# A gated recurrence on eight cores: -rh_hi on VectorE, a narrow fourth product, block steps ten apart

## The chip, the cores and the metric

The kernel runs on the eight cores of one Trainium2 chip, each with 16 of the 128 sequences. The cores don't exchange anything. The time is the device time of the slowest core in microseconds; the median of several executions is given. A profile shows one execution on its slowest core.

## What is computed

A gated recurrent layer runs over 64 time steps, with 128 sequences and 256 features, and its result is added to its input:

```python
def step(h, xs):
    xzt, xrt, xht = xs                      # x @ W_z, x @ W_r, x @ W of this time step
    z = jax.nn.sigmoid(xzt + h @ U_z + vz)  # vz, vr, vh: cond @ C + b, the same for all steps
    r = jax.nn.sigmoid(xrt + h @ U_r + vr)
    hh = jnp.tanh(xht + r * h @ U + vh)
    h_new = (1.0 - z) * h + z * hh
    return (h_new, h_new)
...
x = x + outputs of all 64 steps
```

A step needs the h of the step before it, so the 64 steps are one chain.

## The kernel before

**Layout.** The 256 features lie as two halves (k or m, NC = 2) of 128 partitions, and the 16 sequences as columns (B = 16). A state is thus 128x32. Sums of a step lie in PSUM banks `pre`, one for each gate (R, Z, H) and each of two parities of chunks of 16 steps. ScalarE seeds a bank with the constant part, and TensorE adds the projections of x a few products a step (`project`, L400), ahead of the chunk that needs them.

**Two parts of every number.** A product with U is made from a high part and a low part in 16 bits: u_hi, u_lo, and `h_hi`, `h_lo` (or `rh_hi`, `rh_lo` for r*h). The high parts are **estimates** from gates that lack the low terms: `r_guess`, `hh_guess`, `z_guess`. The low part then holds the difference between the exact value and the estimate, so that the sum is right whatever the estimate was. `rh_lo` is r*h - `rh_hi`, made by one scan over interleaved pairs (`low_of_rh`, L714): the pairs of `rh_terms` hold r in column 0 and -`rh_hi` in column 1.

**The loop, t = 1 to 62.** TensorE's order (L487): the four products u_hi x `rh_hi` for the estimate of hh (`times_u_framed`, L369), low terms of z, some projections, u_lo x `rh_hi`, u_hi x `rh_lo`, then, when `h_hi` is there, the four products of the next `r_guess` (`times_u_guess`, L392), the high terms of z and r for the next step, and the low terms of r. ScalarE's order (L597): r, `hh_guess`, z, copies (seeds, x_hi), z_state, hh (L629), `r_guess`, `z_guess`, and -`rh_hi` of the next step (`take_minus_rh_hi`, L541). VectorE's order (L761): the scan of `rh_lo`, `q_guess`, `minus_s`, `h_hi`, a piece of the low part of x or half an output, `s_less_hi`, the scan of `h_lo`, q, `rh_hi` of the next step (L792), `h_all` (L794), the output (x + h) of the step (L737), and `minus_s_guess` = (1-z_guess)h with its sign turned (L806). Most instructions of VectorE go through the helper `combine` (L706), so they share a line and are told apart by tiles: `frames<-r_guess,frames` is `rh_hi`, `frames<-q_guess,...` is `h_hi`, `terms<-minus_s,frames` is `s_less_hi`, `h_wide<-q,minus_s` is `h_all`. Every engine works its list in order, and semaphores tie them.

**Widened products.** A matmul streams 16 columns that matter. In `times_u_framed` and `times_u_guess` the moving operand is taken from a frame with 32 columns of zeros beside it, 48 columns in all (`beside`, L159); the zeros add nothing to the neighbours' sums.

**Block steps.** Steps in BLOCK_STEPS (L279) leave out the output and `minus_s_guess`; the step after one waits for the exact `minus_s` instead of the estimate. An output that is left out is made in a later step, together with that step's own. In steps of HALVED_BEFORE (L287) an output is made in two halves, one in its own step and one in the next. DONE (L291) lists which outputs are complete after each count of `y_ready`, for the stores on the queue of SyncE (L335).

Of the kernel before, what the change touches and what calls it, by code (L numbers as in the profile page):

```python
# [23 lines left out]
ALU = mybir.AluOpType  # L24
# [9 lines left out]
NC = 2  # L34
R, Z, H = 0, 1, 2
# [32 lines left out]
def gated_recurrence(nc, x, small, u_all, w_all, c_all, out):  # L68
# [4 lines left out]
    with ExitStack() as ctx:  # L73
# [6 lines left out]
        def sem(name):  # L80
            return ctx.enter_context(nc.semaphore(name))
# [84 lines left out]
        def sums_beside(t, g, m):  # L166
            return beside(pre[t // CHUNK % 2][g][:].rearrange("p t m b -> p (t m b)"), (t % CHUNK * NC + m) * B)
# [6 lines left out]
        def guess_beside(t, m):  # L174
            return beside(r_guess_half, (t % (2 * GROUP) * NC + m) * B)
# [43 lines left out]
        hh_summed = sem("hh_summed")  # L219
        r_guess_summed = sem("r_guess_summed")  # L220
        hh_guess_summed = sem("hh_guess_summed")
        r_ready = sem("r_ready")

        terms_ready = sem("terms_ready")
        r_guess_ready = sem("r_guess_ready")
# [2 lines left out]

        gates_ready = sem("gates_ready")
        z_guess_summed, z_guess_ready = sem("z_guess_summed"), sem("z_guess_ready")  # L230
        rh_hi_ready, minus_rh_hi_ready, rh_lo_ready = sem("rh_hi_ready"), sem("minus_rh_hi_ready"), sem("rh_lo_ready")
        s_made = sem("s_made")
        z_state_ready = sem("z_state_ready")
        h_made, h_lo_ready = sem("h_made"), sem("h_lo_ready")
# [1 line left out]
        def z_count(t):  # L236

            return 2 * t if t in (1, T - 1) else 2 * t + 1
# [37 lines left out]

        BLOCK_STEPS = range(3, T - 2, 11)  # L279
        X_LO_PIECES = {}  # L280
        x_steps = iter(range(2 * CHUNK, T))
        for t, n in [(t, 1 + (t in (26, 27))) for t in (*range(6, 14), *range(15, 23), *range(26, 34), *range(37, 43))]:
            start = next(x_steps)
            X_LO_PIECES[t] = (start, n)
            if n == 2:
                next(x_steps)
        HALVED_BEFORE = {44, 45, *range(50, 58)}  # L287
        X_LO_COUNTS = (1, 2) + tuple(sum(start // CHUNK == c for start, _ in X_LO_PIECES.values())
                                                  for c in (2, 3))

        DONE = []  # L291
        for t in range(1, T - 1):
            if t in HALVED_BEFORE:
                DONE.append(t)
            if t not in BLOCK_STEPS and t + 1 not in HALVED_BEFORE:
                DONE.append(t + 1)
# [63 lines left out]
        def _(pe):  # L360
# [5 lines left out]
                                              start=False, stop=last and k == NC - 1, skip_group_check=True)  # L366
                return mm

            def times_u_framed(t, g, weights, name):  # L369
                for k in range(NC):  # L370
                    for m in range(NC):
                        out_wide, part = sums_beside(t, g, m)
                        mm = nc.tensor.matmul(out_wide, weights[:, g, k, m * P:(m + 1) * P], framed[name][:, k, part],  # L373
                                              start=False, stop=False, skip_group_check=True)
                return mm
# [16 lines left out]
            def times_u_guess(t, name):  # L392
                for k in range(NC):
                    for m in range(NC):
                        out_wide, part = guess_beside(t, m)
                        mm = nc.tensor.matmul(out_wide, u_hi[:, R, k, m * P:(m + 1) * P], framed[name][:, k, part],  # L396
                                              start=False, stop=False, skip_group_check=True)
                return mm
# [88 lines left out]
            for t in range(1, T - 1):  # L487
                todo, products = FILLERS.get(t, (0, []))

                pe.wait_ge(rh_hi_ready, t)  # L490
                times_u_framed(t, H, u_hi, "rh_hi").then_inc(hh_guess_summed, 1)
                if 1 < t:

                    pe.wait_ge(z_guess_ready, t - 1)
                    times_u_h_lo(t, Z).then_inc(z_summed, 1)
                project(todo, products[:-1])

                pe.wait_ge(gates_ready, hh_guess_count(t))
                times_u_framed(t, H, u_lo, "rh_hi")
                pe.wait_ge(rh_lo_ready, t)  # L500
                times_u(t, H, u_hi, rh_lo, last=True).then_inc(hh_summed, 1)
                project(todo, products[-1:])
                if t > T - CHUNK:

                    zeros(FREE_LAST)
                elif t % CHUNK == 0:

                    zeros((t // CHUNK + 1) % 2 * 3 + Z)

                pe.wait_ge(h_made, h_hi_count(t))  # L510
                if t == 1 or t % GROUP == GROUP - 2:
                    pe.wait_ge(r_guess_seeded, min(1 + (t + 2) // GROUP, T // GROUP))
                times_u_guess(t + 1, "h_hi").then_inc(r_guess_summed, 1)
                times_u_framed(t + 1, Z, u_hi, "h_hi")
                times_u_framed(t + 1, Z, u_lo, "h_hi").then_inc(z_guess_summed, 1)
                times_u_framed(t + 1, R, u_hi, "h_hi")
                times_u_framed(t + 1, R, u_lo, "h_hi")
                pe.wait_ge(h_lo_ready, t + 1)
                times_u(t + 1, R, u_hi, h_lo, last=True).then_inc(r_summed, 1)
# [10 lines left out]
        def _(act):  # L530
# [9 lines left out]

            def take_minus_rh_hi(t):  # L541
                act.wait_ge(rh_hi_ready, t)
                nc.scalar.activation(minus_rh_hi, rh_hi, ACT.Identity, scale=-1.0).then_inc(minus_rh_hi_ready, 1)  # L543

            def seed(c, g, start=0, n=CHUNK):

                read = (c - 1) * CHUNK
                if read > 0:
                    ready, count = ((r_ready, read - 1), (gates_ready, z_count(read - 1)),
                                    (terms_ready, terms_count(read - 1)))[g]  # L550
                    act.wait_ge(ready, count)
                nc.scalar.copy(pre[c % 2][g][:, start:start + n].rearrange("p t m b -> p t (m b)"),
                               v[:, g].rearrange("p m b -> p (m b)").unsqueeze(1).to_broadcast(
                                   [P, n, NC * B])).then_inc(seeded[g], 1)
# [42 lines left out]
            for t in range(T):  # L597
                c, at = divmod(t, CHUNK)
                if t:

                    act.wait_ge(r_summed, t)
                    nc.scalar.activation(r, sums(t, R), ACT.Sigmoid, scale=back_r).then_inc(r_ready, 1)  # L602

                if 1 < t < T - 1:
                    estimate_hh(t)
# [25 lines left out]
                if 0 < t < T - 1:  # L631
                    act.wait_ge(r_guess_summed, t)
                    nc.scalar.activation(r_guess[:].rearrange("p m b -> p (m b)"), guess_sums(t + 1), ACT.Sigmoid,  # L633
                                         scale=back_r).then_inc(r_guess_ready, 1)
                    if t + 1 < T - 1:
                        act.wait_ge(z_guess_summed, t)
                        nc.scalar.activation(z_guess[:], sums(t + 1, Z), ACT.Sigmoid,
                                             scale=back_z).then_inc(z_guess_ready, 1)
                    take_minus_rh_hi(t + 1)

        @block.vector
        def _(dve):
# [69 lines left out]
                return nc.vector.tensor_tensor_scan(row, flat(factors), flat(terms), 0.0, ALU.mult, ALU.add)  # L712

            def low_of_rh(t):  # L714

                if t == 1:
                    dve.wait_ge(minus_rh_hi_ready, 1)
                else:
                    dve.wait_ge(r_ready, t)
                if t - 1 in BLOCK_STEPS:  # L720
                    dve.wait_ge(h_made, h_count(t - 1))
                scan(rh_row[:].rearrange("p k b two -> p (k b two)"), h_wide[:, t - 1], rh_terms[:]
                     ).then_inc(rh_lo_ready, 1)
# [19 lines left out]
                                        ALU.subtract).then_inc(x_lo_ready[start // CHUNK], 1)  # L743

            dve.wait_ge(x_hi_ready, part_count(1))
            for start in (0, HALF):
                low_of_x(CHUNK + start, HALF)

            dve.wait_ge(gates_ready, z_count(0))
            dve.wait_ge(terms_ready, terms_count(0))  # L750
            z_times(h_hi[:], hh).then_inc(h_made, 1)
            z_times(h_all[:, 0], hh).then_inc(h_made, 1)
# [1 line left out]
            combine(h_lo, h_all[:, 0], h_hi[:], ALU.subtract).then_inc(h_lo_ready, 1)  # L754
            low_of_u(H)

            dve.wait_ge(r_ready, 1)
            combine(rh_hi[:], h_all[:, 0], r, ALU.mult).then_inc(rh_hi_ready, 1)

            pending = 0  # L760
            for t in range(1, T - 1):  # L761
# [8 lines left out]
                else:  # L770
# [3 lines left out]
                combine(h_hi[:], q_guess[:], minus_s[:] if exact else minus_s_guess[:], ALU.subtract  # L774
                        ).then_inc(h_made, 1)

                if t in HALVED_BEFORE:
                    output(slice(pending, t), slice(1, NC)).then_inc(y_ready, 1)
                    pending = t
                if t in X_LO_PIECES:  # L780
                    if X_LO_PIECES[t][0] % CHUNK == 0:
                        dve.wait_ge(x_hi_ready, part_count(X_LO_PIECES[t][0] // CHUNK))
                    low_of_x(*X_LO_PIECES[t])

                dve.wait_ge(h_made, h_hi_count(t))
                combine(s_less_hi, minus_s[:], h_hi[:], ALU.subtract, scale=-1.0).then_inc(terms_ready, 1)
# [7 lines left out]
                combine(h_all[:, t], q[:], minus_s[:], ALU.subtract).then_inc(h_made, 1)  # L794

                if t not in BLOCK_STEPS:
                    dve.wait_ge(h_made, h_count(t))
                    if t + 1 in HALVED_BEFORE:
                        output(slice(pending, t + 1), slice(0, 1))
                    else:  # L800
                        output(slice(pending, t + 1)).then_inc(y_ready, 1)
                        pending = t + 1
# [54 lines left out]
```

## Time and profile before

| | us |
|---|---|
| median of 3 executions | 140.25 (139.84 to 141.2) |
| the profiled execution | 140.19 |
| its span, first to last instruction, slowest core | 138.4 |
| spans of the eight cores | 136.3 to 138.4 |
| VectorE busy | 116.9 of the span |
| ScalarE busy | 101.1 of the span |

The profile gives for each engine its instructions with their start and duration. Four products of one kind are printed as one row (x4): the start of the first and the time to the end of the last. Ends of matmuls are modelled. The first 22 us load and prepare the weights; the loop fills nearly all of the rest.

### The profile page before, as it was taken

The page shows a single profiled execution, that of the slowest core. Times are in us where ns is not written, and L with a number is a line of the kernel's source. Part 1 is how long each engine was busy: PE and PEld are TensorE (multiplying, and loading weights), DVE is VectorE, ACT ScalarE, POOL GpSimd, SP SyncE. Part 2 cuts the span into 40 slices and gives each one's busy share as a digit, 9 for nine tenths or more (in the row PEclk, how much of TensorE's full clock was granted, in tenths as well). Part 3 has the DMA queues.
Part 4 walks back from the last instruction along what each step waited for, and adds up shares of the span by engine and source line. Part 5 has one row for each costly group of instructions (what it writes and reads, how often), then busy time and mean ns, then how long its engine had stood idle before and what let it go on. Part 6 is the DMA issues. An engine that isn't in the chain of part 4 may idle for free.

```text
span 138.3 us, 6824 instructions; the slowest of 8 cores (136.3 to 138.4 us)
## 1 busy us (share of the span) xinstructions
PE 128.2 (93%) x2721; PEld 106.5 (77%) x2721; DVE 116.9 (84%) x739; ACT 101.1 (73%) x545; POOL 5.7 (4%) x12
## 2 busy tenths in 40 slices
PE   7749999999999999999999999999999888889881
PEld 2249897878888878888788888888888677777771
DVE  0462847989999899999899999899999899998993
ACT  3022944888787888888888888887878888878771
POOL 8005200000000000000000000000000000000000
PEclk9975579999999999999999999999999999999999
DMA  4979400000000020000000020000000020000100
GB/s 116 163 188 367 157 0 5 5 5 5 0 5 5 2 79 4 5 5 0 7 5 0 5 83 2 5 0 5 5 0 7 7 76 5 0 5 7 57 5 19
DMA packets 2911, 4.90 MB, mean 35 GB/s; under 512 B 704, under 2 KB 832, under 8 KB 2880
## 3 DMA queue, kind: packets, MB, share of 16 engines
q1 hardware_dynamic: 2880, 4.48, 11.6%
q8 instruction: 21, 0.34, 1.0%
q14 instruction: 10, 0.08, 0.2%
HBM read 3.43 MB, written 1.05 MB: 32 GB/s over the span
## 4 chain that ended last, share of the span: by engine, by line
DVE 77%; PE 10%; DMA 5%; issue 3%; ACT 2%; SPq 1%
DVE row L712 13%; DVE frames L706 13%; DVE rh_row L712 11%; DVE y_sb L734 8%; DVE terms L706 7%; DVE q_guess L706 5%; DMA c_raw<-c 5%; DVE minus_s L726 5%; DVE h_wide L706 5%; PE pre L418 4%; DVE minus_s_guess L726 4%; DVE q L706 4%; PE hh_ps L437 3%; DVE x_lo L742 2%; ACT rh_terms L543 1%
## 5 line engine op out<-in xcount | busy, mean ns | idle before, releaser
L373 PE MATMUL pre<-frames,u_lo 128*128 128x48 f16 x756 | 46.0, 184 | 3.4 <-ACT hh_guess L539 3.4
L373 PE MATMUL pre<-frames,u_hi 128*128 128x48 f16 x756 | 46.0, 184 | 0.2 <-DVE frames L706 0.2
L373 PEld LDWEIGHTS pre<-frames,u_lo 128*128 128x128 f16 x756 | 32.0, 96 | 11.1 <-ACT hh_guess L539 10.0
L373 PEld LDWEIGHTS pre<-frames,u_hi 128*128 128x128 f16 x756 | 32.0, 96 | 4.5 <-DVE frames L706 0.3
L712 DVE TENSOR_TENSOR_SCAN rh_row<-h_wide,rh_terms 128x64 f16<-128x64 f32 x63 | 18.4, 292 | 2.0 <-ACT rh_terms L602 1.7
L712 DVE TENSOR_TENSOR_SCAN row<-factors,terms 128x64 f16<-128x64 f32 x62 | 18.1, 292 | 2.1
L633 ACT ACTIVATE r_guess<-r_ps 128x32 f32<-128x32 f32 x62 | 12.3, 198 | 10.0 <-PE r_ps L396 4.1
L543 ACT ACTIVATE rh_terms<-frames 128x32 f32<-128x32 f16 x63 | 14.6, 232 | 3.8 <-DVE frames L706 0.3
L629 ACT ACTIVATE terms<-pre 128x32 f32<-128x32 f32 x64 | 12.8, 200 | 6.2 <-PE pre L418 1.2
L396 PE MATMUL r_ps<-frames,u_hi 128*128 128x48 f16 x248 | 16.8, 186 | 0.0
L365 PE MATMUL pre<-rh_row,u_hi 128*128 128x16 f16 x252 | 16.2, 172 | 0.3 <-DVE rh_row L712 0.3
L365 PE MATMUL pre<-row,u_hi 128*128 128x16 f16 x252 | 16.3, 173 | 0.0
L386 PE MATMUL pre<-row,u_hi 128*128 128x48 f16 (+1 forms) x252 | 15.4, 179 | 0.0
L626 ACT ACTIVATE factors<-z 128x32 f32<-128x32 f32 x62 | 14.3, 231 | 0.9
L418 PE MATMUL pre<-x_hi,w_hi 128*128 128x256 f32 x48 | 14.8, 365 | 0.0
L396 PEld LDWEIGHTS r_ps<-frames,u_hi 128*128 128x128 f16 x248 | 10.3, 96 | 5.7 <-DVE frames L706 1.6
L418 PE MATMUL pre<-x_lo,w_hi 128*128 128x256 f32 x48 | 14.2, 350 | 0.0
L734 DVE SCALAR_TENSOR_TENSOR y_sb<-h_wide,x_sb 128x32 f32<-128x32 f32 (+2 forms) x66 | 12.5, 190 | 1.9
L418 PE MATMUL pre<-x_hi,w_lo 128*128 128x256 f32 x48 | 14.1, 346 | 0.0
L429 PE MATMUL pre<-const-float32-0.0 128*128 128x512 f16 x32 | 13.1, 485 | 0.8 <-PEq L849 0.8
L539 ACT ACTIVATE hh_guess<-pre 128x32 f32<-128x32 f32 x62 | 12.3, 198 | 0.9
L602 ACT ACTIVATE rh_terms<-pre 128x32 f32<-128x32 f32 x63 | 11.6, 183 | 1.6 <-PE pre L365 1.6
(65 smaller groups left out, 231.0 us busy)
## 6 DMA issues: line engine op xcount, KB each, us to landing
x_sb<-x_t SPq DMA_DIRECT2D x4, 256.0 KB, 8.1
u_raw<-u SPq DMA_DIRECT2D x3, 256.0 KB, 3.5
c_raw<-c SPq DMA_DIRECT2D x3, 256.0 KB, 6.6
w_raw<-w SPq DMA_DIRECT2D x3, 256.0 KB, 8.0
out<-y_sb SPq DMA_DIRECT2D x3, 256.0 KB, 2.4
out<-y_sb SPq DMA_DIRECT2D x1, 192.0 KB, 1.9
out<-y_sb SPq DMA_DIRECT2D x1, 48.0 KB, 1.6
small_sb<-small SPq DMA_DIRECT2D x1, 19.0 KB, 4.9
```

The costliest lines, as they stand in the source:

```text
L365: mm = nc.tensor.matmul(sums(t, g)[:, m], weights[:, g, k, m * P:(m + 1) * P], moving[:, k], start=False, stop=last and k == NC - 1, skip_ ...
L373: mm = nc.tensor.matmul(out_wide, weights[:, g, k, m * P:(m + 1) * P], framed[name][:, k, part], start=False, stop=False, skip_group_check ...
L386: mm = nc.tensor.matmul(bank[:, at - before:at + B + behind], u_hi[:, g, k, m * P:(m + 1) * P], h_lo_row[:, start - before:start + B + beh ...
L396: mm = nc.tensor.matmul(out_wide, u_hi[:, R, k, m * P:(m + 1) * P], framed[name][:, k, part], start=False, stop=False, skip_group_check=True)
L418: mm = nc.tensor.matmul(chunk_sums(c, g, m), weights[:, g, k, m * P:(m + 1) * P], chunk_of(moving, c)[:, :, k], start=False, stop=False, s ...
L429: return nc.tensor.matmul(bank[:], zero.to_broadcast([P, P]), zero.to_broadcast([P, 512]), start=True, stop=True)
L543: nc.scalar.activation(minus_rh_hi, rh_hi, ACT.Identity, scale=-1.0).then_inc(minus_rh_hi_ready, 1)
L626: nc.scalar.activation(z_state, z[:], ACT.Identity, scale=STATE).then_inc(z_state_ready, 1)
L629: nc.scalar.activation(hh, sums(t, H), ACT.Tanh, scale=back_h).then_inc(terms_ready, 1)
L706: return nc.vector.scalar_tensor_tensor(out=place, in0=a, scalar=scale, in1=b, op0=ALU.mult, op1=op)
L712: return nc.vector.tensor_tensor_scan(row, flat(factors), flat(terms), 0.0, ALU.mult, ALU.add)
L734: return nc.vector.scalar_tensor_tensor(out=y, in0=h, scalar=scale, in1=x, op0=ALU.mult, op1=ALU.add)
```

## The change

Four things change together.

- In all steps but block steps (and for t = 1), VectorE makes -`rh_hi`, behind `h_all` and ahead of the output. ScalarE keeps it in block steps and for the first step.
- r and -`rh_hi` count up one semaphore, `rh_terms_ready`, and the scan of `rh_lo` waits for two counts a step.
- In the products of `hh_guess` and of `r_guess`, the fourth of four takes 16 columns instead of 48.
- VectorE's block steps are 3, 13, ... 53 instead of 3, 14, ... 58. The output of a block step gets an instruction of its own in the next step. The pieces of the low part of x and the halved outputs move to other steps, and the low part of chunk 1 is made in one instruction instead of two. One wait ahead of the loop goes.

```diff
-        r_ready = sem("r_ready")
+        rh_terms_ready = sem("rh_terms_ready")
...
-        BLOCK_STEPS = range(3, T - 2, 11)
+        BLOCK_STEPS = range(3, T - 2, 10)
...
-        for t, n in [(t, 1 + (t in (26, 27))) for t in (*range(6, 14), *range(15, 23), *range(26, 34), *range(37, 43))]:
-            start = next(x_steps)
-            X_LO_PIECES[t] = (start, n)
-            if n == 2:
-                next(x_steps)
-        HALVED_BEFORE = {44, 45, *range(50, 58)}
+        for t in (*range(6, 14), *range(15, 23), *range(26, 34), *range(35, 43)):
+            X_LO_PIECES[t] = next(x_steps)
+        HALVED_BEFORE = {5, 23, 25, 43, *range(45, 54)}
...
-            if t in HALVED_BEFORE:
+            if t - 1 in BLOCK_STEPS or t in HALVED_BEFORE:
                 DONE.append(t)
...
-            def times_u_framed(t, g, weights, name):
+            def times_u_framed(t, g, weights, name, short_last=False):
...
+                        if short_last and k == m == NC - 1:
+                            out_wide, part = sums(t, g)[:, m], slice(EDGE, EDGE + B)
...
             def times_u_guess(t, name):
...
+                        if k == m == NC - 1:
+                            out_wide, part = guess_sums(t)[:, m * B:(m + 1) * B], slice(EDGE, EDGE + B)
...
-                times_u_framed(t, H, u_hi, "rh_hi").then_inc(hh_guess_summed, 1)
+                times_u_framed(t, H, u_hi, "rh_hi", short_last=True).then_inc(hh_guess_summed, 1)
...
-                    take_minus_rh_hi(t + 1)
+                    if t in BLOCK_STEPS:
+                        take_minus_rh_hi(t + 1)
...
             def low_of_rh(t):
-
-                if t == 1:
-                    dve.wait_ge(minus_rh_hi_ready, 1)
-                else:
-                    dve.wait_ge(r_ready, t)
+                dve.wait_ge(rh_terms_ready, 2 * t)
...
-            for start in (0, HALF):
-                low_of_x(CHUNK + start, HALF)
-
-            dve.wait_ge(gates_ready, z_count(0))
+            low_of_x(CHUNK, CHUNK)
...
+                if t - 1 in BLOCK_STEPS:
+                    output(slice(pending, t)).then_inc(y_ready, 1)
+                    pending = t
                 if t in HALVED_BEFORE:
                     output(slice(pending, t), slice(1, NC)).then_inc(y_ready, 1)
...
                 if t not in BLOCK_STEPS:
+                    dve.wait_ge(rh_hi_ready, t + 1)
+                    nc.vector.tensor_scalar(minus_rh_hi, rh_hi, -1.0, None, ALU.mult).then_inc(rh_terms_ready, 1)
                     dve.wait_ge(h_made, h_count(t))
```

## Rows read from the trace of the kernel before

**Rows 1.** The page: busy time by engine, and the chain by engine.

```profile
PE 128.2 (93%) x2721; PEld 106.5 (77%) x2721; DVE 116.9 (84%) x739; ACT 101.1 (73%) x545; POOL 5.7 (4%) x12
...
DVE 77%; PE 10%; DMA 5%; issue 3%; ACT 2%; SPq 1%
```

**Rows 2.** Timeline of one ordinary step: start, us, engine, line, operation, tiles.

```profile
73.07 0.19 DVE L706 SCALAR_TENSOR_TENSOR frames<-r_guess,frames 128x32 f16<-128x32 f32 x1
...
73.08 0.26 PE L365 MATMUL pre<-row,u_hi 128*128 128x16 f16 x4
73.17 0.18 DVE L706 SCALAR_TENSOR_TENSOR h_wide<-q,minus_s 128x32 f32<-128x32 f32 x1
73.29 0.23 ACT L543 ACTIVATE rh_terms<-frames 128x32 f32<-128x32 f16 x1
...
73.32 0.27 PE L373 MATMUL pre<-frames,u_hi 128*128 128x48 f16 x4
73.39 0.19 DVE L734 SCALAR_TENSOR_TENSOR y_sb<-h_wide,x_sb 128x32 f32<-128x32 f32 x1
...
73.43 0.18 ACT L602 ACTIVATE rh_terms<-pre 128x32 f32<-128x32 f32 x1
...
73.50 0.18 DVE L726 SCALAR_TENSOR_TENSOR minus_s_guess<-z_guess,h_wide 128x32 f32<-128x32 f32 x1
...
73.62 0.20 ACT L539 ACTIVATE hh_guess<-pre 128x32 f32<-128x32 f32 x1
73.64 0.29 DVE L712 TENSOR_TENSOR_SCAN rh_row<-h_wide,rh_terms 128x64 f16<-128x64 f32 x1
...
73.86 0.19 DVE L706 SCALAR_TENSOR_TENSOR q_guess<-z_guess,hh_guess 128x32 f32<-128x32 f32 x1
...
74.00 0.26 PE L365 MATMUL pre<-rh_row,u_hi 128*128 128x16 f16 x4
74.08 0.19 DVE L706 SCALAR_TENSOR_TENSOR frames<-q_guess,minus_s_guess 128x32 f16<-128x32 f32 x1
...
74.19 0.18 DVE L742 TENSOR_TENSOR x_lo<-x_sb,x_hi 128x32 fp32r<-128x32 f32 x1
74.29 0.20 ACT L629 ACTIVATE terms<-pre 128x32 f32<-128x32 f32 x1
74.31 0.19 DVE L706 SCALAR_TENSOR_TENSOR terms<-minus_s,frames 128x32 f32<-128x32 f32 x1
...
74.33 0.27 PE L396 MATMUL r_ps<-frames,u_hi 128*128 128x48 f16 x4
...
74.64 0.20 ACT L633 ACTIVATE r_guess<-r_ps 128x32 f32<-128x32 f32 x1
...
74.74 0.17 DVE L706 SCALAR_TENSOR_TENSOR q<-factors,terms 128x32 f32<-128x32 f32 x1
...
74.87 0.19 DVE L706 SCALAR_TENSOR_TENSOR frames<-r_guess,frames 128x32 f16<-128x32 f32 x1
```

**Rows 3.** Timeline of VectorE: the first and the last of 62 `rh_hi`.

```profile
24.07 0.19 DVE L706 SCALAR_TENSOR_TENSOR frames<-r_guess,frames 128x32 f16<-128x32 f32 x1
...
134.67 0.19 DVE L706 SCALAR_TENSOR_TENSOR frames<-r_guess,frames 128x32 f16<-128x32 f32 x1
```

**Rows 4.** Timeline of VectorE: one of six block steps.

```profile
87.61 0.19 DVE L706 SCALAR_TENSOR_TENSOR h_wide<-q,minus_s 128x32 f32<-128x32 f32 x1
88.07 0.29 DVE L712 TENSOR_TENSOR_SCAN rh_row<-h_wide,rh_terms 128x64 f16<-128x64 f32 x1 [0.28 <-ACT rh_terms L602]
...
89.51 0.19 DVE L706 SCALAR_TENSOR_TENSOR h_wide<-q,minus_s 128x32 f32<-128x32 f32 x1
```

**Rows 5.** Timeline of VectorE ahead of the loop, three instructions in one row.

```profile
8.38 0.31 DVE L671 TENSOR_SCALAR scales<-exponent 128x3 int32<-128x3 int32 x3
```

**Rows 6.** Products by the tile `row`: ns at least, median, most; forms.

```profile
L365 PE MATMUL pre<-row,u_hi x252: 169/169/183, 21.6 to 134.8; 128*128 128x16 f16 x126
L386 PE MATMUL pre<-row,u_hi x252: 169/183/185, 21.9 to 134.9; 128*128 128x48 f16 x119, 128*128 128x16 f16 x7
```

More of the change, by code:

```diff
@@ L230, in gated_recurrence @@
         z_guess_summed, z_guess_ready = sem("z_guess_summed"), sem("z_guess_ready")
-        rh_hi_ready, minus_rh_hi_ready, rh_lo_ready = sem("rh_hi_ready"), sem("minus_rh_hi_ready"), sem("rh_lo_ready")
+        rh_hi_ready, rh_lo_ready = sem("rh_hi_ready"), sem("rh_lo_ready")
         s_made = sem("s_made")
@@ L272, in gated_recurrence @@
         X_HI_STEPS = {4: (2, 0), 5: (2, HALF), CHUNK + 8: (3, 0), CHUNK + 9: (3, HALF)}
-        BLOCK_STEPS = range(3, T - 2, 11)
+        BLOCK_STEPS = range(3, T - 2, 10)
         X_LO_PIECES = {}
         x_steps = iter(range(2 * CHUNK, T))
-        for t, n in [(t, 1 + (t in (26, 27))) for t in (*range(6, 14), *range(15, 23), *range(26, 34), *range(37, 43))]:
-            start = next(x_steps)
-            X_LO_PIECES[t] = (start, n)
-            if n == 2:
-                next(x_steps)
-        HALVED_BEFORE = {44, 45, *range(50, 58)}
-        X_LO_COUNTS = (1, 2) + tuple(sum(start // CHUNK == c for start, _ in X_LO_PIECES.values())
+        for t in (*range(6, 14), *range(15, 23), *range(26, 34), *range(35, 43)):
+            X_LO_PIECES[t] = next(x_steps)
+        HALVED_BEFORE = {5, 23, 25, 43, *range(45, 54)}
+        X_LO_COUNTS = (1, 1) + tuple(sum(step // CHUNK == c for step in X_LO_PIECES.values())
                                                   for c in (2, 3))
@@ L542, in take_minus_rh_hi @@
                 act.wait_ge(rh_hi_ready, t)
-                nc.scalar.activation(minus_rh_hi, rh_hi, ACT.Identity, scale=-1.0).then_inc(minus_rh_hi_ready, 1)
+                nc.scalar.activation(minus_rh_hi, rh_hi, ACT.Identity, scale=-1.0).then_inc(rh_terms_ready, 1)
             def seed(c, g, start=0, n=CHUNK):
@@ L548, in seed @@
                 if read > 0:
-                    ready, count = ((r_ready, read - 1), (gates_ready, z_count(read - 1)),
+                    ready, count = ((rh_terms_ready, 2 * (read - 1)), (gates_ready, z_count(read - 1)),
                                     (terms_ready, terms_count(read - 1)))[g]
@@ L601, in _ @@
                     act.wait_ge(r_summed, t)
-                    nc.scalar.activation(r, sums(t, R), ACT.Sigmoid, scale=back_r).then_inc(r_ready, 1)
+                    nc.scalar.activation(r, sums(t, R), ACT.Sigmoid, scale=back_r).then_inc(rh_terms_ready, 1)
                 if 1 < t < T - 1:
@@ L755, in _ @@
             low_of_u(H)
-            dve.wait_ge(r_ready, 1)
+            dve.wait_ge(rh_terms_ready, 1)
             combine(rh_hi[:], h_all[:, 0], r, ALU.mult).then_inc(rh_hi_ready, 1)
@@ L780, in _ @@
                 if t in X_LO_PIECES:
-                    if X_LO_PIECES[t][0] % CHUNK == 0:
-                        dve.wait_ge(x_hi_ready, part_count(X_LO_PIECES[t][0] // CHUNK))
-                    low_of_x(*X_LO_PIECES[t])
+                    if X_LO_PIECES[t] % CHUNK == 0:
+                        dve.wait_ge(x_hi_ready, part_count(X_LO_PIECES[t] // CHUNK))
+                    low_of_x(X_LO_PIECES[t], 1)
                 dve.wait_ge(h_made, h_hi_count(t))
```

## The prediction

> **What bounds the kernel now.** I read the engine busy times and the chain of waits first, then the timeline of one step, then a step in which VectorE leaves work out, then the forms of single instructions. The page says that TensorE is busy for 93% of the span, VectorE for 84%, and that VectorE holds 77% of the chain [rows 1]. These shares alone mislead: an engine that runs in order is put on the chain wherever it is not visibly idle. What sets the pace is seen in one step [rows 2], from `rh_hi` at 73.07 to the next `rh_hi` at 74.87, 1.80 us. The reader is to see one loop of waits in it with no slack: `rh_hi` ends at 73.26; its four products (L373) start at 73.32 and end at 73.59; ScalarE takes `hh_guess` at 73.62 and ends at 73.82; VectorE's `q_guess` starts at 73.86, `h_hi` at 74.08 (it ends at 74.27); the four products of `r_guess` (L396) run from 74.33 to 74.60; ScalarE takes `r_guess` at 74.64 and ends at 74.84; `rh_hi` starts at 74.87. Every link starts 0.03 to 0.06 after the one before it. I call it the loop of estimates.
>
> A second path meets it at `q_guess`. The products of L365 end at 73.34, but ScalarE first issues -`rh_hi` (L543, 73.29) and so starts r only at 73.43; r ends at 73.61, VectorE's scan starts at 73.64 and `q_guess` 0.22 later, at 73.86 too. So the loop of estimates and the path over r are equally late, and shortening one of them alone gains nothing.
>
> The stretch from the first `rh_hi` in the loop to the last is 134.67 - 24.07 = 110.60 us over 61 steps [rows 3]. Six of these are block steps, in which VectorE makes no output and no early (1-z)h; from the `h_all` of one of them, 87.61, to the next `h_all`, 89.51, it is 1.90 us [rows 4]. The other 55 take (110.60 - 6 x 1.90) / 55 = 1.804 us each. These 55 steps are the place where the change has to be worth something.
>
> **The change, part by part.** *-rh_hi from ScalarE to VectorE, in 56 of 62 steps.* On ScalarE it removes one activation of 0.23 us. r then starts as soon as its products are done: 73.34 + 0.04 (the gap that `r_guess` and `hh_guess` show behind theirs) = 73.38, ends at 73.56, and the scan can start at 73.59 instead of 73.64. `hh_guess` doesn't move by this: it waits for its products (73.59), not for ScalarE.
>
> On VectorE it adds one instruction behind `h_all`, waiting for `rh_hi`. `rh_hi` ends at 73.26, and a VectorE instruction that waits for another starts 0.03 to 0.04 behind its end (`h_all` ends at 73.35, the output starts at 73.39), so -`rh_hi` starts at 73.29 to 73.30. The output behind it started at 73.39 anyway, since it waits for `h_all`. The new instruction thus lies in a hole of 0.11 us that the engine now spends waiting. Its issue time isn't in the trace: no VectorE TENSOR_SCALAR of 128x32 runs before. Bounds: 0.075 from below (three TENSOR_SCALARs of 128x3 take 0.31 together, the last of them 0.16 [rows 5]), and 0.21 from above (the 128x64 scan at 73.64 to `q_guess` at 73.86 [rows 2]). I take 0.11, the spacing of the 128x32 instructions that wait for nothing (73.39 to 73.50, 74.08 to 74.19): same width, one operand fewer. Then the output starts at 73.40, the early (1-z)h at 73.51, the scan at 73.61 to 73.62 (r is there at 73.59): 0.02 to 0.03 earlier than now. What hides the instruction is the wait for `h_all`; without that cover it would cost 0.11 us a step.
>
> Where VectorE itself is the next limit: its loop in order is `rh_hi`, 0.23 to -`rh_hi`, 0.11 to the output, 0.11, 0.11 to the scan, 0.21 to `q_guess`, 0.22 to `h_hi`, 0.23 to `s_less_hi`, 0.43 to q (74.31 to 74.74), 0.11 to the next `rh_hi`: 1.76 us [rows 2]. That is the floor under any gain.
>
> *The shorter fourth product.* Two groups lie on the loop of estimates, those of `hh_guess` and of `r_guess`. In each the last product gets 16 columns instead of 48. Products of 16 columns last 169 ns, those of 48 columns 183 ns (the median of either kind [rows 6]), so each group ends 14 ns earlier, 28 ns a step. These ends are modelled, so I look at the reader of the result: ScalarE starts the tanh of L629 at 74.29 behind a 16-column group that ends at 74.26, and `r_guess` at 74.64 behind a 48-column group that ends at 74.60 [rows 2]. The offset is the same, so the difference in length is real for the reader. The starts of the products stay put, because each follows the one before it at its own pace and only the last one's end is waited for.
>
> The Trainium skill, "TensorE: Matmul & The Clock Gate", section "Back-to-back issue gap", speaks against this: it gives 1 to 64 columns the same 60 cycles, by which the narrower product would free nothing. In the trace the width does show in the length, 169 against 183 ns; by that rule the sum below would shrink to the 0.1 us of the last step, by the rows it is 1.7 us.
>
> Step for step: `hh_guess` 14 ns earlier, so `q_guess` at 73.845, and the scan must start by 73.63, which it does (73.61 to 73.62). `h_hi` 14 ns earlier, `r_guess` 28 ns earlier, `rh_hi` 28 ns earlier at 74.84, if VectorE is free: q at 74.74 less 0.014, plus 0.11, is 74.84 as well. It just fits. New step: 1.804 - 0.028 = 1.776, above the floor of 1.76.
>
> *Block steps.* Again six (3, 13, ... 53 for 3, 14, ... 58). In them ScalarE still makes -`rh_hi`, so the path over r stays, and only the `r_guess` product counts: 1.90 - 0.014. The steps must be ten apart because a step now has 13 VectorE instructions for 12. I counted the stream in the code: from one block step's `h_all` to the next there are 127 instructions and one wait that stands alone, 128, before and after the change, and the first block's place is the same too (one `x_lo` and one wait fewer ahead of the loop, two -`rh_hi` more). So whatever a 128th instruction costs falls where it fell, between `h_all` at 87.61 and the scan at 88.07 [rows 4], where VectorE waits for r. No row shows its price; I take nothing, with a bound of six times 0.35 us (0.46 less one issue) if it lay in the open.
>
> *The rest at nothing.* The output of a block step gets an instruction of its own in the next step, between `h_hi` and `s_less_hi`, where `x_lo` fits today (74.08, 74.19, 74.31 [rows 2]); no step gets two there. The halved outputs use the same two holes. `x_lo` in one piece, and the wait that goes, lie ahead of the loop, before a wait of VectorE for ScalarE's first tanh; bounds: nothing to 0.1 us. The seeds wait for a count that was reached a chunk earlier; no DMA issue moves but with the steps. In the last step r goes ahead of nothing and the scan behind it gains about 0.05 us.
>
> **The sum.** 55 x 0.028 + 6 x 0.014 + 0.05 = 1.54 + 0.08 + 0.05 = 1.67 us. The profiled execution took 140.19 us, with a span of 138.4, about the median of the runs shown (140.25). 140.19 - 1.67 = 138.5 us, 1.2% less.
>
> **The rivals.**
> 1. *Only half arrives.* `rh_hi` comes to its new place with no room left on VectorE. If the added instruction or the waits take 0.02 us more than I gave them, the step falls by 0.014 instead of 0.028: 55 x 0.014 + 0.13 = 0.9 us, 139.3. For it: the margins are of the size of the rounding. Against: the new instruction has one operand fewer than the one whose spacing I used.
> 2. *The short product frees nothing*, because the last product of a group holds its place whatever its width. Then `q_guess` still waits for `hh_guess` at 73.86 and r's earlier start is idle: 140.1. Against it: 169 ns against 183.
> 3. *Slower: -`rh_hi` is wide on VectorE.* The loop of VectorE is 1.76 with an issue time of 0.11. From 0.12 it takes from the gain, from about 0.15 it is slower than today (1.80), and at the scan's 0.21 a step takes 1.86: 55 x 0.06 = 3.3, 143.5. For it: VectorE is at 84% busy and in order. Against it: every 128x32 instruction in the step, whatever its operands, is spaced 0.11.
> 4. *The 128th instructions come out of their hole* in spite of the count: six times up to 0.35 against the gain of 1.67, about 140.6. I have no row for it, only the count.
>
> **How the numbers follow.** The forecast 0.58, rival 1 0.16, rival 2 0.12, rival 3 0.09, rival 4 0.05. One per cent, about what a measurement can tell from no change, is 138.85. The forecast's own range is 138.2 to 138.9: some of it lies within 1%, so faster is 0.52, same 0.37 (the rest of the forecast, rivals 1 and 2, and half of 4: 0.06 + 0.16 + 0.12 + 0.03), slower 0.11 (rival 3 and the other half of 4). The range from 138.0 to 140.3 takes in the forecast and rivals 1 and 2.
>
> **What would show it.** In the profile after, ordinary steps of 1.775 us; r starting about 0.31 behind `rh_hi` (now 0.36) and the first scan 0.54 to 0.55 (now 0.57); `hh_guess` and `r_guess` 14 and 28 ns earlier in the step; -`rh_hi` spaced 0.11 or less from the output; block steps at 1.89, with the scan still waiting for r. A step of 1.79 with `rh_hi` directly behind q would be rival 1; a `hh_guess` still 0.55 to 0.56 behind `rh_hi`, rival 2; a scan later than 0.57, rival 3; an idle VectorE with nothing to wait for, rival 4.

## The result and the profile after

| | before | after |
|---|---|---|
| median, us | 140.08 (139.79 to 141.69, 6 executions) | 138.79 (137.69 to 140.46, 6 executions) |
| ratio after to before | | 0.9893, 95% interval 0.9852 to 0.9934 |
| loop, first to last `rh_hi`, in the profile | 110.60 | 108.85 |
| ordinary step | 1.80 | 1.775 |

The kernel became faster by about 1.1%, and the forecast was 1.2% (138.5 us, range 138.0 to 140.3). The total came out as forecast, and the reason given for one part of it did not. Of the six executions after, 140.46 (the profiled one) and 139.06 count as slow, since a core or a die in them is late against the others; the ratio leaves slow executions out, the medians don't.

The page of the profile after, busy time by engine and the chain by engine, which answer to [rows 1]:

```profile
PE 126.3 (91%) x2721; PEld 105.6 (76%) x2721; DVE 117.0 (84%) x805; ACT 95.0 (69%) x489; POOL 5.9 (4%) x12
...
DVE 66%; PE 17%; DMA 7%; ACT 4%; issue 2%; SPq 1%
```

ScalarE is busy 6 us less, VectorE the same in spite of 66 instructions more. Its share of the chain fell from 77% to 66%; within the loop a part of the chain now runs over TensorE's products of L374, 5% of the span (in `e11_after_again` below, whose loop starts at 23.74, VectorE's share is 67%, so the late start isn't the reason). The profiled execution took 140.46 us and its span is 138.6, no shorter than before: its slowest core comes to its first `rh_hi` only at 26.04, where the core shown before came at 24.07. The wait that makes it late lies ahead of the loop and waits for products with C, whose data come by DMA; it was 2.7 us before. The view is that of VectorE's waits: who waited for whom, us in total, times, longest.

```profile
DVE v_plain L682 <- PE hh_ps L440: 5.8, 1, 5.8
```

So the loop has to be compared, not the span. The timeline of VectorE gives the first and the last `rh_hi`, as in [rows 3]:

```profile
26.04 0.19 DVE L710 SCALAR_TENSOR_TENSOR frames<-r_guess,frames 128x32 f16<-128x32 f32 x1
...
134.89 0.19 DVE L710 SCALAR_TENSOR_TENSOR frames<-r_guess,frames 128x32 f16<-128x32 f32 x1
```

134.89 - 26.04 = 108.85 us against 110.60: 1.75 us less, where 1.62 were forecast for the loop. The other seven cores of this execution lie between 108.88 and 108.94, those of the execution before between 110.41 and 110.49; by the median core the loop went from 110.47 to 108.91, 1.56 us less. The forecast of 1.62 lies between the two, and differences of 0.1 to 0.2 us between two runs are no more than what the cores of one execution differ by. This is the measure used for the experiments below, because it leaves out the varying way to the loop. One ordinary step after, as [rows 2] showed one before:

```profile
74.26 0.19 DVE L710 SCALAR_TENSOR_TENSOR frames<-r_guess,frames 128x32 f16<-128x32 f32 x1
...
74.36 0.18 DVE L710 SCALAR_TENSOR_TENSOR h_wide<-q,minus_s 128x32 f32<-128x32 f32 x1
74.48 0.18 DVE L800 TENSOR_SCALAR rh_terms<-frames 128x32 f32<-128x32 f16 x1
...
74.50 0.26 PE L374 MATMUL pre<-frames,u_hi 128*128 128x48 f16 x4
74.58 0.20 ACT L605 ACTIVATE rh_terms<-pre 128x32 f32<-128x32 f32 x1
74.58 0.19 DVE L734 SCALAR_TENSOR_TENSOR y_sb<-h_wide,x_sb 128x32 f32<-128x32 f32 x1
...
74.80 0.20 ACT L542 ACTIVATE hh_guess<-pre 128x32 f32<-128x32 f32 x1
74.81 0.29 DVE L716 TENSOR_TENSOR_SCAN rh_row<-h_wide,rh_terms 128x64 f16<-128x64 f32 x1
...
75.03 0.19 DVE L710 SCALAR_TENSOR_TENSOR q_guess<-z_guess,hh_guess 128x32 f32<-128x32 f32 x1
...
75.25 0.19 DVE L710 SCALAR_TENSOR_TENSOR frames<-q_guess,minus_s_guess 128x32 f16<-128x32 f32 x1
...
75.50 0.26 PE L399 MATMUL r_ps<-frames,u_hi 128*128 128x48 f16 x4
...
75.80 0.20 ACT L636 ACTIVATE r_guess<-r_ps 128x32 f32<-128x32 f32 x1
...
75.92 0.17 DVE L710 SCALAR_TENSOR_TENSOR q<-factors,terms 128x32 f32<-128x32 f32 x1
...
76.03 0.19 DVE L710 SCALAR_TENSOR_TENSOR frames<-r_guess,frames 128x32 f16<-128x32 f32 x1
```

From `rh_hi` at 74.26 to the next at 76.03 are 1.77 us. A row of four products shows the width of the first; the fourth has 16 columns. -`rh_hi` (L800) fills the hole behind `h_all` and the output follows it 0.10 later. r (L605) starts 0.32 behind `rh_hi` (before: 0.36), the first scan 0.55 (0.57), `hh_guess` 0.54 (0.55), `q_guess` 0.77 (0.79), `h_hi` 0.99 (1.01), `r_guess` 1.54 (1.57). q goes at 75.92, and `rh_hi` 0.11 behind it.

A block step after, on VectorE, beside [rows 4]: 1.87 us from `h_all` to `h_all`, where it was 1.90.

```profile
83.24 0.18 DVE L710 SCALAR_TENSOR_TENSOR h_wide<-q,minus_s 128x32 f32<-128x32 f32 x1
83.70 0.29 DVE L716 TENSOR_TENSOR_SCAN rh_row<-h_wide,rh_terms 128x64 f16<-128x64 f32 x1 [0.28 <-ACT rh_terms L605]
83.91 0.18 DVE L710 SCALAR_TENSOR_TENSOR q_guess<-z_guess,hh_guess 128x32 f32<-128x32 f32 x1
84.01 0.18 DVE L726 SCALAR_TENSOR_TENSOR minus_s<-z,h_wide 128x32 f32<-128x32 f32 x1
...
85.11 0.19 DVE L710 SCALAR_TENSOR_TENSOR h_wide<-q,minus_s 128x32 f32<-128x32 f32 x1
```

### The profile page after: what moved, and what is told of

It is laid out like the page before. It is cut to its first block, busy times and chain, and to the rows that moved or that the text cites. A ratio compares the mean times of both kernels' runs of the same rounds, so it can differ in the third digit from the quotient of the medians.

```text
span 138.6 us, 6833 instructions; the slowest of 8 cores (134.3 to 138.6 us)
## 1 busy us (share of the span) xinstructions
PE 126.3 (91%) x2721; PEld 105.6 (76%) x2721; DVE 117.0 (84%) x805; ACT 95.0 (69%) x489; POOL 5.9 (4%) x12
## 3 DMA queue, kind: packets, MB, share of 16 engines
HBM read 3.43 MB, written 1.05 MB: 32 GB/s over the span
## 4 chain that ended last, share of the span: by engine, by line
DVE 66%; PE 17%; DMA 7%; ACT 4%; issue 2%; SPq 1%
DVE row L716 11%; DVE frames L710 10%; DVE rh_row L716 9%; DMA c_raw<-c 7%; DVE terms L710 6%; DVE y_sb L734 5%; PE pre L374 5%; DVE q_guess L710 5%; DVE minus_s L726 4%; DVE rh_terms L800 4%; PE pre L421 4%; DVE h_wide L710 3%; DVE minus_s_guess L726 3%; DVE q L710 3%; PE hh_ps L440 3%; PE pre L432 2%
## 5 line engine op out<-in xcount | busy, mean ns | idle before, releaser
L374 PE MATMUL pre<-frames,u_lo 128*128 128x48 f16 x756 | 46.0, 184 | 3.2 <-ACT hh_guess L542 3.2
L374 PE MATMUL pre<-frames,u_hi 128*128 128x48 f16 x756 | 45.2, 183 | 0.2 <-DVE frames L710 0.2
L374 PEld LDWEIGHTS pre<-frames,u_lo 128*128 128x128 f16 x756 | 32.1, 96 | 10.3 <-ACT hh_guess L542 9.4
L374 PEld LDWEIGHTS pre<-frames,u_hi 128*128 128x128 f16 x756 | 32.0, 96 | 3.7 <-DVE frames L710 0.3
L605 ACT ACTIVATE rh_terms<-pre 128x32 f32<-128x32 f32 x63 | 12.5, 199 | 9.7 <-PE pre L363 2.0
L399 PE MATMUL r_ps<-frames,u_hi 128*128 128x48 f16 x248 | 16.0, 183 | 0.0
L399 PEld LDWEIGHTS r_ps<-frames,u_hi 128*128 128x128 f16 x248 | 10.2, 96 | 6.1 <-DVE frames L710 2.9
L421 PE MATMUL pre<-x_hi,w_hi 128*128 128x256 f32 x48 | 14.4, 354 | 0.0
L421 PE MATMUL pre<-x_lo,w_hi 128*128 128x256 f32 x48 | 14.1, 346 | 0.0
L734 DVE SCALAR_TENSOR_TENSOR y_sb<-h_wide,x_sb 128x32 f32<-128x32 f32 (+2 forms) x75 | 13.9, 185 | 0.0
L421 PE MATMUL pre<-x_hi,w_lo 128*128 128x256 f32 x48 | 13.8, 339 | 0.0
L610 ACT ACTIVATE z<-pre 128x32 f32<-128x32 f32 x64 | 12.7, 198 | 0.2
```

What stands on the lines that cost most here:

```text
L421: mm = nc.tensor.matmul(chunk_sums(c, g, m), weights[:, g, k, m * P:(m + 1) * P], chunk_of(moving, c)[:, :, k], start=False, stop=False, s ...
L610: nc.scalar.activation(z[:], sums(t, Z), ACT.Sigmoid, scale=back_z).then_inc(gates_ready, 1)
L734: return nc.vector.scalar_tensor_tensor(out=y, in0=h, scalar=scale, in1=x, op0=ALU.mult, op1=ALU.add)
```

## The experiments

Two theories stood at the start. Mine: two paths meet at `q_guess`, the loop of estimates and the path over r, so -`rh_hi` on VectorE and the short products are worth something only together. The rival: one of them is the whole gain. The place of the 128th instructions was a third matter, for which only a count of the code spoke.

**Long fourth products, -`rh_hi` on VectorE** (`e1_long_fourth`).

```diff
-                        if k == m == NC - 1:
-                            out_wide, part = guess_sums(t)[:, m * B:(m + 1) * B], slice(EDGE, EDGE + B)
...
-                times_u_framed(t, H, u_hi, "rh_hi", short_last=True).then_inc(hh_guess_summed, 1)
+                times_u_framed(t, H, u_hi, "rh_hi").then_inc(hh_guess_summed, 1)
```

> The changed kernel with all fourth products at 48 columns again; -rh_hi stays on VectorE. From the first to the last rh_hi it was 110.60 us before and 108.85 after. If two paths meet at q_guess (mine), r and the scan come earlier and q_guess still waits for hh_guess 0.79 behind rh_hi: ordinary steps 1.80, block steps 1.90, loop 110.5 to 110.7, time about 140.0. If moving -rh_hi is worth something by itself, the steps fall by 0.02 to 0.03, loop about 109.2, time about 138.8.

Measured: 139.58 us against 139.74 of the kernel before beside it, ratio 0.9992 (0.9973 to 1.001). First and last `rh_hi`, and one step:

```profile
23.48 0.19 DVE L708 SCALAR_TENSOR_TENSOR frames<-r_guess,frames 128x32 f16<-128x32 f32 x1
...
133.95 0.19 DVE L708 SCALAR_TENSOR_TENSOR frames<-r_guess,frames 128x32 f16<-128x32 f32 x1
```

```profile
74.22 0.19 DVE L708 SCALAR_TENSOR_TENSOR frames<-r_guess,frames 128x32 f16<-128x32 f32 x1
...
74.53 0.20 ACT L603 ACTIVATE rh_terms<-pre 128x32 f32<-128x32 f32 x1
...
74.76 0.29 DVE L714 TENSOR_TENSOR_SCAN rh_row<-h_wide,rh_terms 128x64 f16<-128x64 f32 x1
74.78 0.20 ACT L540 ACTIVATE hh_guess<-pre 128x32 f32<-128x32 f32 x1
...
75.01 0.19 DVE L708 SCALAR_TENSOR_TENSOR q_guess<-z_guess,hh_guess 128x32 f32<-128x32 f32 x1
```

The loop is 110.47 us, as before. The scan comes at 0.54 behind `rh_hi` instead of 0.57, and `q_guess` stays at 0.79, behind `hh_guess` (74.78 + 0.20). So moving -`rh_hi` alone gains nothing, as both my theory and that of the short products demanded.

**Short fourth products, everything else as before** (`e2_short_only`). The kernel before, with -`rh_hi` on ScalarE and block steps eleven apart, plus:

```diff
+                        if short_last and k == m == NC - 1:
+                            out_wide, part = sums(t, g)[:, m], slice(EDGE, EDGE + B)
...
+                        if k == m == NC - 1:
+                            out_wide, part = guess_sums(t)[:, m * B:(m + 1) * B], slice(EDGE, EDGE + B)
...
-                times_u_framed(t, H, u_hi, "rh_hi").then_inc(hh_guess_summed, 1)
+                times_u_framed(t, H, u_hi, "rh_hi", short_last=True).then_inc(hh_guess_summed, 1)
```

> The kernel before with only the two fourth products at 16 columns; -rh_hi stays on ScalarE and block steps eleven apart. Mine: hh_guess comes 14 ns earlier and is idle, because q_guess still follows the scan, 0.79 behind rh_hi; only r_guess gains: steps 1.79, loop 110.60 - 61 x 0.014 = 109.75, time about 139.2. If the short products are the whole gain and r's path has slack: steps 1.775, loop 108.9. If they free nothing: 110.6.

Measured: 138.14 us, ratio 0.9869 (0.9823 to 0.9915). First and last `rh_hi`, and one step:

```profile
23.89 0.19 DVE L710 SCALAR_TENSOR_TENSOR frames<-r_guess,frames 128x32 f16<-128x32 f32 x1
...
132.74 0.19 DVE L710 SCALAR_TENSOR_TENSOR frames<-r_guess,frames 128x32 f16<-128x32 f32 x1
```

```profile
73.89 0.19 DVE L710 SCALAR_TENSOR_TENSOR frames<-r_guess,frames 128x32 f16<-128x32 f32 x1
...
74.25 0.18 ACT L606 ACTIVATE rh_terms<-pre 128x32 f32<-128x32 f32 x1
...
74.44 0.20 ACT L543 ACTIVATE hh_guess<-pre 128x32 f32<-128x32 f32 x1
74.47 0.29 DVE L716 TENSOR_TENSOR_SCAN rh_row<-h_wide,rh_terms 128x64 f16<-128x64 f32 x1
...
74.68 0.18 DVE L710 SCALAR_TENSOR_TENSOR q_guess<-z_guess,hh_guess 128x32 f32<-128x32 f32 x1
...
74.78 0.18 DVE L730 SCALAR_TENSOR_TENSOR minus_s<-z,h_wide 128x32 f32<-128x32 f32 x1
...
74.89 0.19 DVE L710 SCALAR_TENSOR_TENSOR frames<-q_guess,minus_s_guess 128x32 f16<-128x32 f32 x1
```

The loop is 108.85 us: the whole gain of the change, without -`rh_hi` on VectorE. My theory falls here. r still starts at 0.36 and the scan at 0.58 behind `rh_hi`, as before, and `q_guess` does start only 0.21 behind the scan. But it lasts 0.18 instead of 0.19, the next instruction follows 0.10 instead of 0.11 later, and `h_hi` stands at 1.00. The views by the tile `q_guess` show it over all 61 steps (ns: least, median, most), first of the kernel before, then of this one:

```profile
L706 DVE SCALAR_TENSOR_TENSOR q_guess<-z_guess,hh_guess x61: 191/192/195, 24.9 to 133.7; 128x32 f32<-128x32 f32 x61
```

```profile
L710 DVE SCALAR_TENSOR_TENSOR q_guess<-z_guess,hh_guess x61: 178/180/185, 24.7 to 131.7; 128x32 f32<-128x32 f32 x61
```

So an instruction that the scan alone holds up, and whose operands are there when the engine comes free, gives back at its end what it lost at its start: here 74.68 + 0.18, which is the same 74.86 as a start 0.03 behind `hh_guess` (74.44 + 0.20) and the usual 0.19 would have given.

**Only the fourth product of `hh_guess` short** (`e3_short_hh_only`), with -`rh_hi` on VectorE.

```diff
             def times_u_guess(t, name):
...
-                        if k == m == NC - 1:
-                            out_wide, part = guess_sums(t)[:, m * B:(m + 1) * B], slice(EDGE, EDGE + B)
```

> The changed kernel with the fourth product of r_guess at 48 columns again, that of hh_guess at 16. Mine: each of the two is worth 14 ns a step once r is early: steps 1.79, block steps 1.89 to 1.90, loop 109.7 to 109.8. If the group of hh_guess alone limits: 108.9; if that of r_guess alone: 110.6.

```profile
23.40 0.19 DVE L708 SCALAR_TENSOR_TENSOR frames<-r_guess,frames 128x32 f16<-128x32 f32 x1
...
133.13 0.19 DVE L708 SCALAR_TENSOR_TENSOR frames<-r_guess,frames 128x32 f16<-128x32 f32 x1
```

109.73 us: 0.74 less than with both long (110.47) and 0.88 more than with both short (108.85). Each of the two products is worth 0.012 to 0.014 us a step, and the gains add.

**All four products of both groups short** (`e4_all_four_short`).

```diff
-                        if short_last and k == m == NC - 1:
+                        if short_last:
...
-                        if k == m == NC - 1:
+                        if True:
                             out_wide, part = guess_sums(t)[:, m * B:(m + 1) * B], slice(EDGE, EDGE + B)
```

> The changed kernel with all four products of hh_guess and of r_guess at 16 columns. Mine: starts follow each other 0.025 apart whatever the width and only the last end is waited for, so nothing changes: steps 1.775, loop 108.85. If the width sets the pace, three more products in each group gain up to 13 ns each: steps down to 1.70, loop about 104. If TensorE's granted clock falls with less work, its row in the loop shows less than nine tenths and the loop is longer than 110.

Measured by the same two rows: 132.47 - 23.58 = 108.89 us, nothing more. From the second product of a group on, the starts lie 25 ns apart at 16 columns as at 48. Only the width of the last product counts, since only its end is waited for. The granted clock over the loop was 1.00 (2.4 GHz), as in the changed kernel.

**The 128th instruction moved by five** (`e5_five_more_ahead`).

```diff
             low_of_x(CHUNK, CHUNK)
+            for i in range(5):
+                combine(x_plus_s[:, 0, i:i + 1], x_sb[:, CHUNK, 0, i:i + 1], x_sb[:, CHUNK, 0, i:i + 1], ALU.add)
```

> The changed kernel with five more one-column VectorE instructions ahead of the loop, where VectorE waits 0.8 us for ScalarE's first tanh anyway. So each 128th instruction of VectorE lies five instructions earlier in the step, between h_hi and s_less_hi of the block step instead of behind its h_all. If a 128th instruction holds VectorE up (what the placing of the block steps supposes): six gaps of VectorE there that nothing in the profile ends, and a loop that is longer than 108.85 by six times the hold less 0.1 us. If it costs nothing: loop 108.85, no gap.

Measured: 132.75 - 23.91 = 108.84 us; the six block steps stay at 1.87 to 1.88, and no step is longer than it was. **No block steps** (`e6_no_block_steps`) puts the 128th instructions into ordinary steps:

```diff
-        BLOCK_STEPS = range(3, T - 2, 10)
+        BLOCK_STEPS = range(0)
```

> The changed kernel with no block steps at all: every step makes its output, its early (1-z)h and -rh_hi on VectorE. If a 128th instruction costs nothing: 61 steps of 1.775, loop 108.3, 0.6 us shorter than 108.85. If each holds VectorE up by more than the 0.10 us that a block step costs: some five or six steps longer than 1.88 and a loop longer than 108.85.

```profile
24.01 0.19 DVE L710 SCALAR_TENSOR_TENSOR frames<-r_guess,frames 128x32 f16<-128x32 f32 x1
...
132.21 0.19 DVE L710 SCALAR_TENSOR_TENSOR frames<-r_guess,frames 128x32 f16<-128x32 f32 x1
```

108.20 us: all 61 steps are 1.77 to 1.78, none is longer. A 128th instruction of VectorE cost nothing in either run, and the six block steps cost 0.65 us.

**-`rh_hi` behind the output** (`e7_minus_behind_output`), to size the slack of the path over r.

```diff
-                    dve.wait_ge(rh_hi_ready, t + 1)
-                    nc.vector.tensor_scalar(minus_rh_hi, rh_hi, -1.0, None, ALU.mult).then_inc(rh_terms_ready, 1)
                     dve.wait_ge(h_made, h_count(t))
...
                         output(slice(pending, t + 1)).then_inc(y_ready, 1)
                         pending = t + 1
+                    dve.wait_ge(rh_hi_ready, t + 1)
+                    nc.vector.tensor_scalar(minus_rh_hi, rh_hi, -1.0, None, ALU.mult).then_inc(rh_terms_ready, 1)
```

> The changed kernel with -rh_hi on VectorE behind the output instead of ahead of it; the count of instructions is the same. -rh_hi then ends about 0.62 behind rh_hi, and the scan starts at 0.65 instead of 0.556. What I held at first (q_guess starts 0.21 behind the scan and lasts its 0.19): h_hi goes from 1.00 to 1.09, steps 1.86, loop 113.7. What the second run suggests (a q_guess that is already released when the scan goes through lasts 0.17, so the scan may be as late as 0.59 at no cost): steps 1.835, loop 112.2.

Measured: 142.23 and 141.20 us in two executions, against 140.11 for one of the kernel before beside it. The loop is 112.28 us, longer than before. One step, and the tile `q_guess` over all of them:

```profile
75.01 0.19 DVE L710 SCALAR_TENSOR_TENSOR frames<-r_guess,frames 128x32 f16<-128x32 f32 x1
...
75.45 0.17 DVE L806 TENSOR_SCALAR rh_terms<-frames 128x32 f32<-128x32 f16 x1
...
75.53 0.18 DVE L726 SCALAR_TENSOR_TENSOR minus_s_guess<-z_guess,h_wide 128x32 f32<-128x32 f32 x1
...
75.65 0.29 DVE L716 TENSOR_TENSOR_SCAN rh_row<-h_wide,rh_terms 128x64 f16<-128x64 f32 x1
...
75.86 0.17 DVE L710 SCALAR_TENSOR_TENSOR q_guess<-z_guess,hh_guess 128x32 f32<-128x32 f32 x1
...
76.06 0.19 DVE L710 SCALAR_TENSOR_TENSOR frames<-q_guess,minus_s_guess 128x32 f16<-128x32 f32 x1
...
76.12 0.37 PE L421 MATMUL pre<-x_lo,w_hi 128*128 128x256 f32 x1
...
76.32 0.26 PE L399 MATMUL r_ps<-frames,u_hi 128*128 128x48 f16 x4
...
76.62 0.20 ACT L636 ACTIVATE r_guess<-r_ps 128x32 f32<-128x32 f32 x1
...
76.85 0.19 DVE L710 SCALAR_TENSOR_TENSOR frames<-r_guess,frames 128x32 f16<-128x32 f32 x1
```

```profile
L710 DVE SCALAR_TENSOR_TENSOR q_guess<-z_guess,hh_guess x61: 164/166/184, 24.2 to 134.7; 128x32 f32<-128x32 f32 x61
```

The scan stands at 0.64 behind `rh_hi`, because it waits for the end of -`rh_hi` (75.45 + 0.17). `q_guess` 0.21 later lasts 0.166, and `h_hi` comes at 1.05. That is the second theory's value (0.64 + 0.21 + 0.17 + 0.03 = 1.05); with a `q_guess` of 0.19 it would be 1.07 to 1.08. The step is 1.84, nearer to the 1.835 of the second theory than to the 1.86 of the first. What is over lies on TensorE: `rh_hi` starts 0.03 behind the end of `r_guess` (76.62 + 0.20), as in all 61 steps, and the products of `r_guess` (L399) start 0.07 behind the end of `h_hi` (76.06 + 0.19), where in the changed kernel they start 0.06 behind it (75.25 + 0.19 and 75.50). Ahead of them in TensorE's list is a projection (L421), which is late because it follows the products with `rh_lo`; that it holds them up was not tried. The order of one instruction is thus worth 3.4 us of loop, 112.28 against 108.85.

**The pieces put together**, timed on one chip against the kernel before (140.08 us, 11 executions). `e8_no_block_timed` is the kernel of `e6_no_block_steps`. `e9_before_short_no_block` and `e10_before_no_block` are `e2_short_only` and the kernel before with

```diff
-        BLOCK_STEPS = range(3, T - 2, 11)
+        BLOCK_STEPS = range(0)
```

and `e11_after_again` is the changed kernel, unedited.

> The changed kernel without block steps once more, timed, since its one look showed no step longer than the others: loop 108.2 by its profile, 0.65 us less than the changed kernel. If the profiled execution is like the others: about 0.6 us less than the changed kernel, 137.6 to 138.0, ratio to before about 0.984. If a 128th instruction holds VectorE up only where no profile is taken: not faster than the changed kernel, ratio 0.989 or more.

> The kernel before with only two edits: the short fourth products, and no block steps; -rh_hi stays on ScalarE. If -rh_hi on VectorE brings nothing in the loop and a 128th instruction costs nothing: 61 steps of 1.775, loop 108.2 to 108.3, time within 0.1 us of the changed kernel without block steps. If -rh_hi on VectorE is needed once block steps are gone: steps of 1.79 or more, loop 109.2.

> The kernel before with one edit, no block steps. If a block step costs 0.10 us and buys nothing: 61 steps of 1.80, loop 110.47 - 6 x 0.10 = 109.85. If a 128th instruction costs more there: longer than 110.4.

> The changed kernel again, beside the two above on one chip: loop 108.9 by its profile; ratio to before 0.987 to 0.990, and about 0.6 us above the two without block steps if those cost 0.10 us each.

| kernel | us, median | ratio to before (95%) | loop, us |
|---|---|---|---|
| changed, again (e11) | 138.32 | 0.9875 (0.9828 to 0.9922) | 108.92 |
| changed, no block steps (e8) | 137.80 | 0.9840 (0.9804 to 0.9876) | 108.17 |
| before + short products, no block steps (e9) | 137.61 | 0.9824 (0.9791 to 0.9857) | 108.32 |
| before, no block steps (e10) | 140.37, one execution | | 109.81 |

First and last `rh_hi` of e9:

```profile
23.27 0.19 DVE L710 SCALAR_TENSOR_TENSOR frames<-r_guess,frames 128x32 f16<-128x32 f32 x1
...
131.59 0.19 DVE L710 SCALAR_TENSOR_TENSOR frames<-r_guess,frames 128x32 f16<-128x32 f32 x1
```

In e10 the loop is 109.80 to 109.88 us on the eight cores, against 110.41 to 110.60 before; its one execution is no shorter because its slowest core reaches the loop at 25.06. e9, two edits to the kernel before, has the lowest median of all that were run; by its interval it can't be told from e8, and both have a lower median than the changed kernel, with intervals that overlap its own. On the eight cores its loop takes 108.25 to 108.33 us and e8's 108.16 to 108.35, so even without block steps -`rh_hi` may stay on ScalarE.

## Why the prediction was right, and where it was wrong

**The short products: right, and all of the gain.** 28 ns a step were forecast; e1, e3 and the changed kernel give 110.47, 109.73 and 108.85, that is 1.62 us over 61 steps, 27 ns a step (25 by their median cores, 110.46 and 108.91). `hh_guess` starts 0.54 behind `rh_hi`, where it started at 0.55 to 0.56, so rival 2 fell. The Trainium skill, "TensorE: Matmul & The Clock Gate", gives for a product of N columns at the upper clock (398 + N)/2.4 ns in "Single matmul latency", by which, as an estimate, 32 columns fewer end 13 ns earlier. The trace agrees, with 14 [rows 6]. The Trainium skill, same page, section "Back-to-back issue gap", gives 1 to 64 columns the same 60 cycles. For the starts the trace agrees: they lie 25 ns apart at either width, and in e4 three narrower products in each group brought nothing. The end of the last product is another matter, as the 14 ns show.

**The path over r: wrong.** The step that failed is "the loop of estimates and the path over r are equally late, and shortening one of them alone gains nothing". Two starts 0.22 apart were taken for a limit. In [rows 2] `q_guess` at 73.86 was released by `hh_guess` (73.82 + 0.04), not by the scan, and the scan would have let it end earlier: behind it an operation of this size lasts 0.166 us (e7), not 0.192. From the scan's start to `h_hi` are then 0.21 + 0.17 + 0.03 = 0.41 us, and with `h_hi` at 1.01 the scan had until 0.60; it stood at 0.57. So the path over r had 0.03 us of slack before and about 0.02 once the products are short (e2: `h_hi` at 1.00, so 0.59, and the scan at 0.57 to 0.58), and r's earlier start went into slack. The forecast time didn't hang on this step, because the change holds both parts; the forecast for the short products alone, which did, missed by 0.9 us of loop (e2: 109.75 against 108.85). The row that could have said so was there: q at 74.74, behind the other scan, lasts 0.17 where the rest last 0.19.

**-`rh_hi` on VectorE: hidden, as forecast.** It starts 0.22 behind `rh_hi`, the output follows 0.10 later, and the scan isn't late by it. That the scan would go at 0.54 to 0.55 is right, but not for the reason given: it waits for r, which lasts 0.20 now that ScalarE is idle ahead of it (before, right behind L543, 0.18). Rival 3 fell: where VectorE waits for nothing else, the next instruction follows -`rh_hi` 0.08 later (e7, 75.45 to 75.53), less than the 0.11 taken. What e7 pays is not this room but the scan's wait for the end of -`rh_hi`.

**The margin behind q: right.** `rh_hi` stands 0.11 behind q, directly behind `r_guess` (76.00 + 0.03). Rival 1 fell.

**Block steps: mis-sized.** 0.014 less was forecast for each and 0.03 came, because the path over r has the same give there: in the block step above `q_guess` lasts 0.18 and `minus_s` follows it 0.10 later. Six of them give 0.1 us more than forecast, while an ordinary step gave 0.025 (median core) to 0.028 of its 0.028. That the loop gained 1.56 to 1.75 us, around the 1.62 of the sum, is thus in part luck: the two errors offset each other. **The last step** was put at 0.05 us and gave 0.02: from the last `rh_hi` to the end of VectorE's last output it is 1.87 us before and 1.85 after.

**The 128th instructions: wrong in what they were taken for.** The hole in which they lay hid nothing (e5, e6), so that the steps must be ten apart was wrong too. The Trainium skill, "Runtime: NRT & Kernel Launch", section "Instruction fetch mechanics", says that the sequencer fetches ahead on its own and that crossing a block of instructions is mostly hidden; the trace agrees, with no step of e6 above 1.78 us. Rival 4 had nothing behind it. The change kept six block steps that cost 0.65 us.

## What to carry to other kernels

Where two paths meet at one instruction at the same time, ask which of the two released it, and whether the other would have let it end earlier: a start that coincides is not a limit. In the groups of short products here, only the width of the product that is waited for counted, so narrowing that one alone is enough. An arrangement that guards against a cost should be run once without the guard before it is moved with care.

## What was not expected of the hardware

An operation of VectorE that is held up by nothing but a 128x64 scan is shorter than the 191 to 195 ns that the same operation lasts when a semaphore releases it (`q_guess` in the kernel before): 180 ns in the median where the scan holds it up by 0.01 us (e2), 166 where by 0.08 (e7). ScalarE shows something alike: r lasts 0.18 right behind another activation and 0.20 after idle time. Why the profile has these shorter was not tried. No 128th instruction of VectorE showed a cost in the four runs without block steps: all steps of e6, e8 and e9 take 1.77 to 1.78 us, those of e10 1.80 to 1.81.
